# State products on 64x64 tiles, the turned queries on VectorE, fewer waits per claim, and new orders in an eight-core linear-attention sandwich

### What does this kernel compute?

```python
# six layers of causal linear attention: 16 heads of 8, 128 features, x is [4, 1024, 128]
phi(x)  = concat(exp(u - |x|^2/2), exp(-u - |x|^2/2)) * 16 ** -0.5     # u = x @ omega, x scaled
kv      = einsum('bhclm,bhcld->bhcmd', Kc, Vc)             # per chunk
kv_pre  = cumsum(kv, chunks) - kv                          # the state before the chunk
scores  = tril(einsum('bhcim,bhcjm->bhcij', Qc, Kc))
num     = einsum('bhcij,bhcjd->bhcid', scores, Vc) + einsum('bhcim,bhcmd->bhcid', Qc, kv_pre)
den     = scores.sum(-1) + einsum('bhcim,bhcm->bhci', Qc, ks_pre)
a       = (num / (den + 1e-6)) @ Wo + bo
h1      = layer_norm(out + a);  out = layer_norm(h1 + relu(h1 @ W1 + bf1) @ W2 + bf2)
# after the six layers: x + LN(out), three blocks of quantised low-rank linears with gelu, a last LN
```

### What was edited?

The state products take 64 rows by 64 columns of the array, with the state laid out over four heads and zeros kept for the heads that are not a row's own, so `attend_state` issues 16 products a task in place of 32. `add_state` masks a broadcast of the sums to 512 columns in place of 256, against a new table `columns_of_own_head`. The turned queries are written by VectorE in place of GpSimd. A claim waits once for each holder of its banks, and the scores no longer wait again for the logits that `scores` has waited for. The sums of task `it` (`attend_chunks`, `attend_state`) and half of the second feed-forward product move from the end of an iteration to the start of the next. The loads for the low-rank blocks go out one for each layer in place of four together. Bank assignments and the orders of all engines, in the steady part and in `end`, are new.

```diff
@@ claim
+            last = {}
             for bank, held in list(zip(banks_of(step, t), HELD_BEFORE[step, t]))[which]:
+                if held is not None and (step, held) != ("SC", ("LQK", t)):
+                    last[held, held[0] == "LQK" and bank in banks_of(*held)[-2:]] = bank
+            for (held, _), bank in last.items():
                 released(eng, bank, held)
@@ attend_state, PE
-                            for g in range(4):
-                                rg = slice(32 * g, 32 * g + 32)
+                            for g in range(2):
+                                rg = slice(64 * g, 64 * g + 64)
                                 for f in range(2):
-                                    at, to = CH * s + HALF * x, 32 * ((g + f) % 4)
-                                    ins = nc.tensor.matmul(attn_bank(f)[to:to + 32, at:at + HALF],
-                                                           SF[rg, buf, s, f, 32 * x:32 * x + 32],
+                                    at, to = CH * s + HALF * x, 64 * ((g + f) % 2)
+                                    ins = nc.tensor.matmul(attn_bank(f)[to:to + 64, at:at + HALF],
+                                                           SF[rg, buf, s, x, 2 * f:2 * f + 2, :].rearrange("p b c -> p (b c)"),
                                                            PQ[rg, buf, f, s, HALF * x:HALF * x + HALF],
                                                            start=False, stop=True, skip_group_check=True)
@@ layers, PE
                 def layers(it):
+                    if full_task(it - 3):
+                        second_product(it - 3, "W1a", (0, 1))
+                    if full_task(it - 1):
+                        attend_chunks(it - 1)
+                    if any_task(it):
+                        keys_by_token(it)
                     if full_task(it - 2):
                         h1_by_feature(it - 2)
-                    if any_task(it):
-                        keys_by_token(it)
+                    if full_task(it - 1):
+                        attend_state(it - 1)
...
                         key_values(it)
-                    if full_task(it):
-                        attend_chunks(it)
...
-                    if full_task(it - 2):
-                        second_product(it - 2, "W1a", (0, 1))
-                    if full_task(it):
-                        attend_state(it)
@@ add_state, DVE
-                    own = half("KV", t).rearrange("p (n a c) -> p n a c", a=2, c=SLOT)
-                    nc.vector.tensor_tensor(KVM[:, :].rearrange("p s f (x a c) -> p (s f x) a c", x=2, a=2), own,
-                                            PARM[:, :].unsqueeze(1).unsqueeze(3).to_broadcast([128, 4 * CPT, 2, SLOT]),
-                                            ALU.mult).then_inc(drained[banks_of("KV", t)[0]], 1)
+                    nc.vector.tensor_tensor(KVM[:, :].rearrange("p s x (f b) k -> p (s x f) b k", b=2),
+                                            half("KV", t).rearrange("p (n k) -> p n k", k=2 * SLOT).unsqueeze(2)
+                                            .to_broadcast([128, 4 * CPT, 2, 2 * SLOT]),
+                                            OWNC[:, :, :].unsqueeze(1).to_broadcast([128, 4 * CPT, 2, 2 * SLOT]), ALU.mult).then_inc(drained[banks_of("KV", t)[0]], 1)
@@ turn_phi_q, from GpSimd to VectorE
+                def turn_phi_q(t):
+                    dve.wait_ge(q_read, nth(t))
+                    attended(dve, t - 2)
+                    both = QE[:, t % 2].rearrange("p f (s h) x i -> p (f s) h (x i)", h=2)
+                    nc.vector.tensor_tensor(PQ[:, t % 2].rearrange("p f s q -> p (f s) q"), both[:, :, 0, :], both[:, :, 1, :],
+                                            ALU.add).then_inc(turned, 1)
@@ layers, DVE
+                    if full_task(it - 3):
+                        feed_forward_sum(it - 3)
                     if full_task(it - 2):
                         normalise_1(it - 2)
                     if full_task(it - 3):
-                        feed_forward_sum(it - 3)
                         statistics_2(it - 3)
...
                     if full_task(it):
+                        turn_phi_q(it)
                         mask(it, 0)
@@ layers, GpSimd
+                    if full_task(it - 3):
+                        h1_tokens(it - 3)
                     if full_task(it - 2):
                         layer_rstd_1(it - 2)
-                    if full_task(it - 3):
-                        h1_tokens(it - 3)
...
-                    if full_task(it):
-                        turn_phi_q(it)
@@ loads, SP
-                after_state(TASKS - 7)
-                sp.dma_start(QI[:, :, :], q_int).then_inc(q_in, 16)
-                sp.dma_start(QSB[:, :], q_scales_b).then_inc(q_in, 16)
-                sp.dma_start(LA[:, :, :], lora_a).then_inc(q_in, 16)
-                sp.dma_start(QB[:, :, :], q_bias[0].partition_broadcast(128)).then_inc(qb_in, 16)
+                    after_state(NBLK * l - 2)
+                    low_rank(l - 1)
```

More of the change, by code:

```diff
@@ L42 @@
 ITERATIONS = range(-1, LAST)
[L45 to L61, removed]
@@ new lines @@
+STEADY = [("AVM", 1, (4, 5)), ("KT", 0, (7,)), ("HT", 2, (6,)), ("SC", 0, (0, 1, 2, 3)), ("XD", 3, (6,)),
+          ("W1b", 2, (5,)), ("T", 1, (4,)), ("W1a", 2, (7,)), ("VP", -1, (6,)), ("QP", -1, (5,)), ("AT", 1, (4,)),
+          ("KP", -1, (7,)), ("W2", 2, (6,)), ("WO", 1, (4,)), ("KV", 0, (5,)), ("LQK", -1, (0, 1, 2, 3))]
+END = [("AVM", L2, (4, 5)), ("KT", L3, (7,)), ("HT", L1, (6,)), ("T", L2, (4,)), ("SC", L3, (0, 1, 2, 3)),
+       ("W1a", L1, (7,)), ("AT", L2, (4,)), ("XD", L0, (6,)), ("W1b", L1, (5,)), ("WO", L2, (4,)), ("KV", L3, (1,)),
+       ("AVM", L3, (4, 5)), ("W2", L1, (7,)), ("HT", L2, (6,)), ("KP", P0, (3,)), ("W1b", L2, (7,)), ("T", L3, (4,)),
+       ("VP", P0, (5,)), ("W1a", L2, (1,)), ("AT", L3, (4,)), ("XD", L1, (0,)), ("WO", L3, (4,)), ("W2", L2, (7,)),
+       ("LQK", P0, (2, 3)), ("HT", L3, (1,)), ("KT", P0, (3,)), ("KP", P1, (4,)), ("VP", P1, (7,)), ("KV", P0, (6,)),
+       ("W1b", L3, (5,)), ("XD", L2, (4,)), ("LQK", P1, (2, 3)), ("W1a", L3, (4,)), ("QP", O0, (1,)),
+       ("KP", O0, (6,)), ("W2", L3, (5,)), ("LQK", O0, (0, 1, 2, 3)), ("VP", O0, (4,)), ("KT", P1, (7,)),
+       ("XD", L3, (5,)), ("SC", O0, (0, 1, 2, 3)), ("KT", O0, (7,)), ("KP", O1, (5,)), ("QP", O1, (6,)),
+       ("KV", P1, (4,)), ("KV", O0, (5,)), ("LQK", O1, (0, 1, 2, 3)), ("AVM", O0, (4, 5)), ("VP", O1, (6,)),
+       ("T", O0, (5,)), ("SC", O1, (0, 1, 2, 3)), ("KT", O1, (6,)), ("AT", O0, (4,)), ("KV", O1, (6,)),
+       ("WO", O0, (7,)), ("AVM", O1, (4, 5)), ("T", O1, (4,)), ("HT", O0, (6,)), ("RANK", O1, (2,)),
+       ("AT", O1, (7,)), ("W1a", O0, (5,)), ("WO", O1, (7,)), ("W1b", O0, (6,)), ("W2", O0, (6,)), ("HT", O1, (7,)),
+       ("W1b", O1, (4,)), ("WEFF0", O1, (5,)), ("W1a", O1, (7,)), ("W2", O1, (4,)), ("WROWS", O1, (6,)),
+       ("WEFF1", O1, (7,)), ("WEFF2", O1, (7,)), ("WFOLD", O1, (7,))]
@@ L226, in sandwich @@
         SM = sb("scores_masked", [128, 4, 2, CPT, 2, HALF])
-        SF = sb("state", [128, 2, CPT, 2, 2 * 2 * SLOT])
-        KVM = sb("kv_of_own_head", [128, CPT, 2, 2 * 2 * SLOT])
+        SF = sb("state", [128, 2, CPT, 2, 2 * 2, 2 * SLOT])
+        KVM = sb("kv_of_own_head", [128, CPT, 2, 2 * 2, 2 * SLOT])
+        OWN4 = sb("head_of_four", [128, 4])
+        OWNC = sb("columns_of_own_head", [128, 2, 2 * SLOT])
         OS = sb("attn_num_den", [128, 2, CPT, CH])
@@ L428, in column, with half_sums @@
             return COL[:, COLUMNS[name] + n:COLUMNS[name] + n + 1]
+        def half_sums(ap, h):
+            slots = ap.rearrange("p x b (a c) -> p b x a c", a=2)
+            first = slots[:, :, h, 0, :]
+            return bass.AP(first.tensor, first.offset, [first.ap[0], first.ap[1], [SLOT + 8 * SLOT * (1 - 2 * h), 2], first.ap[2]])
         def half_slots(ap, h):
@@ L448, in after_state, with low_rank @@
                     sp.wait_ge(state_step, 4 * t + 2)
+                def low_rank(n):
+                    if n == 0:
+                        sp.dma_start(QI[:, :, :], q_int).then_inc(q_in, 16)
+                    if n == 1:
+                        sp.dma_start(QSB[:, :], q_scales_b).then_inc(q_in, 16)
+                    if n == 2:
+                        sp.dma_start(LA[:, :, :], lora_a).then_inc(q_in, 16)
+                    if n == 3:
+                        sp.dma_start(QB[:, :, :], q_bias[0].partition_broadcast(128)).then_inc(qb_in, 16)
                 tokens(0)
@@ L558, in key_values @@
                         for f in range(2):
-                            at = CH * s + 64 * f
+                            sums = half("KV", t).rearrange("p (s x f c) -> p s x f c", s=CPT, x=2, f=2)[:, s, :, f, :]
                             for g in range(4):
-                                ins = nc.tensor.matmul(half("KV", t)[32 * g:32 * g + 32, at:at + 64],
```

(44 more changed lines are left out.)

96 lines of the change are left out of this document (45 added, 51 removed).

### Where does the old version spend its time?

One profiled execution on the slowest core, in us unless ns is written; L12 is line 12 of the kernel. 1 busy time (PEld: TensorE's weight loads), 2 busy tenths in 40 slices (PEclk: granted clock), 3 DMA queues, 4 the chain that ended last, 5 costly groups with the idle time before them and its releaser, 6 DMA issues.

```text
span 343.9 us, 16776 instructions; the slowest of 8 cores (338.2 to 343.9 us)
## 1 busy us (share of the span) xinstructions
PE 309.4 (90%) x7187; PEld 262.7 (76%) x7187; DVE 243.0 (71%) x591; ACT 213.6 (62%) x463; POOL 181.8 (53%) x247
## 2 busy tenths in 40 slices
PE   6978899999999999999998999997699998788994
PEld 5856778888878888887886878886578876568883
DVE  6368488778787678777877777876287758746865
ACT  2545776867865866875785785685366676445240
POOL 4524548555666564666663765654366536135432
PEclk9899999999999999999999999999899999999999
DMA  7220200021001022001022001015200000000000
GB/s 132 88 73 25 66 4 13 25 65 62 7 4 34 2 65 66 2 5 34 4 64 66 4 3 34 8 60 130 92 4 3 5 0 4 2 4 2 1 2 31
DMA packets 4636, 11.09 MB, mean 32 GB/s; under 512 B 652, under 2 KB 2004, under 8 KB 4564
## 3 DMA queue, kind: packets, MB, share of 16 engines
q1 hardware_dynamic: 4032, 9.66, 9.2%
q10 hardware_dynamic: 532, 0.37, 0.9%
HBM read 9.76 MB, written 0.26 MB: 29 GB/s over the span
## 4 chain that ended last, share of the span: by engine, by line
PE 67%; DVE 16%; issue 8%; POOL 3%; ACT 2%; DMA 2%; ACTq 0%; POOLq 0%; DVEq 0%
PE banks L674 11%; PE banks L507 6%; PE banks L604 6%; PE banks L654 6%; PE banks L611 5%; PE banks L596 5%; DVE state L1432 5%; PE banks L528 5%; PE banks L573 4%; PE banks L544 3%; PE banks L661 3%; PE banks L620 3%; DVE x_normed_cur L1426 2%; DVE ln_stats L1304 2%; PE banks L561 2%
## 5 line engine op out<-in xcount | busy, mean ns | idle before, releaser
L1373 DVE TENSOR_TENSOR scores_masked<-banks,causal 128x1024 f32<-128x1024 f32 x44 | 53.5, 1222 | 21.4 <-PE banks L507 20.7
L674 PE MATMUL banks<-w_ffn,ff_feat 128*128 128x128 f32 x352 | 50.0, 286 | 1.1 <-ACT ff_feat L1134 1.1
L674 PEld LDWEIGHTS banks<-w_ffn,ff_feat 128*128 128x128 f32 x352 | 42.5, 191 | 9.3 <-issue 6.5
L1072 ACT ACTIVATE phi_k<-banks 128x512 f32<-128x512 f32 x24 | 14.3, 597 | 51.6 <-PE banks L596 51.6
L1134 ACT ACTIVATE ff_feat<-banks,tables_by_feature 128x256 f32<-128x256 f32 x88 | 36.7, 477 | 6.1 <-PE banks L661 4.6
L1050 ACT ACTIVATE lines_squares<-banks,b_qk 128x256 f32<-128x256 f32 x92 | 36.2, 476 | 6.6 <-PE banks L578 6.1
L1770 POOL TENSOR_TENSOR ln_rstd<-ln_var_eps,minus_half 128x2 f32<-128x2 f32 x22 | 15.4, 700 | 44.4 <-DVE ln_var_eps L1398 44.2
L1432 DVE TENSOR_TENSOR state<-state,kv_of_own_head 128x64 f32<-128x64 f32 x90 | 36.1, 401 | 3.1
L507 PE MATMUL banks<-phi_q_by_parity,phi_k 32*64 32x128 f32 x1408 | 29.9, 284 | 8.3 <-issue 7.5
L1774 POOL TENSOR_TENSOR ln_rstd<-ln_var_eps,minus_half 128x2 f32<-128x2 f32 x22 | 15.5, 703 | 38.3 <-DVE ln_var_eps L1406 38.2
L1797 POOL TENSOR_TENSOR phi_q_turned<-phi_q_by_parity 128x512 f32<-128x512 f32 x22 | 28.1, 1279 | 13.3 <-ACT phi_q_by_parity L1064 13.3
(11 more groups left out here) (157 smaller groups left out, 781.6 us busy)
## 6 DMA issues: line engine op xcount, KB each, us to landing
w_ffn<-packed_w_ffn SPq DMA_DIRECT2D x6, 512.0 KB, 3.9
layer_rows<-packed_layer_rows SPq DMA_DIRECT2D x5, 512.0 KB, 3.9
w_attn<-packed_w_attn SPq DMA_DIRECT2D x5, 256.0 KB, 2.6
x_in_tok<-x SPq DMA_DIRECT2D x4, 128.0 KB, 6.9
q_int<-packed_q_int SPq DMA_DIRECT2D x1, 384.0 KB, 5.9
lora_a<-packed_lora_a SPq DMA_DIRECT2D x1, 384.0 KB, 8.3
q_bias_rows<-packed_q_bias SPq DMA_DIRECT2D x1, 384.0 KB, 8.3
layer_rows<-packed_layer_rows SPq DMA_DIRECT2D x1, 320.0 KB, 8.2
```

The lines of the kernel that those rows point to most:

```text
L674: ins = nc.tensor.matmul(chunks("W2", t)[:, s, :], Y[:, t % 2, f, CH * s:CH * s + CH], WD[:, l, f, :], start=(first and s == 0 and f == ti ...
L1373: nc.vector.tensor_tensor(SM[:, 2 * pair:2 * pair + 2].rearrange("p g f s a i -> p (g f s a) i"), P[:, 2 * pair:2 * pair + 2, :].rearrange ...
```

### How long did it take before?

| what | value |
|---|---|
| median of 3 runs | 347.91 us (347.11 to 348.51) |
| the profiled execution | 345.73 us, span of its slowest core 343.9 us (338.2 to 343.9 us over the cores) |
| granted TensorE clock of the cores | 0.985 to 0.999 of full speed |
| PE busy | 309.4 us (90%), 7187 instructions |
| VectorE (DVE) busy | 243.0 us (71%), 591 instructions |
| ScalarE (ACT) busy | 213.6 us (62%), 463 instructions |
| GpSimd (POOL) busy | 181.8 us (53%), 247 instructions |
| chain that ended last | PE 67%, DVE 16%, issue 8%, POOL 3%, ACT 2%, DMA 2% |

### Faster or slower?

Faster: a run takes 5.5% less time than it did.

| | before | after |
|---|---|---|
| median | 347.51 us (4 runs) | 328.1 us (4 runs, 326.81 to 328.64) |
| ratio | | 0.9446, 95% interval 0.9419 to 0.9472 |
| spans of the cores | 338.2 to 343.9 us | 321.4 to 326.4 us |
| first scores start, median of the cores | 14.1 us | 13.3 us |
| a task, first to twentieth scores, over 19 | 12.71 us | 11.78 us |

The account below looks back on a forecast made before the run. The prediction took TensorE to bound the steady part, with VectorE second. State products, gaps and waits, VectorE's charge, and loads with the new end summed as 347.9 - 5 - 2 + 2 - 1 = 342 us, range 335 to 349 us.

Parts of the forecast that it names:

- the gaps and waits of TensorE's stream: Before logits and scores: fewer waits and earlier masked scores may close a third of a 0.32 us gap; 2 us gained.
- the spread loads with the new end: Low-rank loads and new order of the end: 1 us gained, as they act where TensorE is least full.
- VectorE's added work: Turned queries about 0.65 us, wider state mask about 0.3 us: VectorE about 10.7 us of a 12.4 us task.
- The state products: TensorE's group in each task: 0.50 to 0.58 us for 0.78, some 5 us gained over 22 tasks.
- The charge of 2 us for the norms: Layer norms wait longer behind VectorE, GpSimd answers sooner for their reciprocal roots: 2 us net lost.
- The way to the other side: At state sums and norms before the next transpose, TensorE waits 0.5 us in 22 tasks: 351 us; slower by over 0.5%: 0.16.

### Why the forecast had the direction and missed the size

The forecast was 342.0 us, 335 to 349; the kernel took 328.1 us. The direction was right. The sum was short by 14 us: it gave 2 us to the gaps and waits of TensorE's stream and 1 us to the spread loads with the new end, which were worth far more, charged 2 us for VectorE's added work, whose larger part was a gain in the finished kernel, and added its terms as if each paid by itself.

**The main cause.** The kernel became faster because two things came together: half as many state products (16 a task on 64x64 tiles for 32 on 32x32 tiles), and an order of the engines in which TensorE waits little for VectorE. Apart from these, four loads for the last blocks are spread and no longer arrive in one burst, and the turned queries on VectorE added a little. With one part of the finished kernel put back as it was, the old orders and banks cost 18.1 us (346.2 us), the 32x32 tiles 11.9 us (340.0), the turn on GpSimd 3.5 us (331.6), one wait for each bank 1.6 us (329.7), unresolved. With one part alone put into the old kernel, the 64x64 tiles lost 1.2 us, the merged waits lost 3.4 us, the spread loads gained 5.4 us, and the new orders together with the spread loads 4.3 us, no more than the loads by themselves. The tiles and the orders are complements: neither has a gain of its own. The loads were not put back in the finished kernel, so their worth there is not shown. Nor was it separated how much of the smaller differences comes from where in the stream a stop happens to fall: with the merged waits alone a stop of 2 us stood in the serial end.

**Why they need each other.** Under the old orders the state products came last in the iteration, and right behind them TensorE transposed the normed h1 (the first layer norm's output) that VectorE had just made. In the old kernel 0.12 us passed in between; with the tiles alone 0.43 us, and with everything but the orders 0.50 us: TensorE came there sooner and VectorE did not. The orders gave VectorE time as well: with the tiles alone 384 of its 720 additions for the state on eight cores ran beside GpSimd's two operations that put gain and bias on h1 and took 587 ns on average, for 292 ns with GpSimd idle; in the finished kernel 70 of 720 did. Under the new orders the products with the masked scores and the keys' transposes also stand ahead of the transposes of h1: between logits and h1 TensorE has 2.7 us of work (1.09 + 1.03 + 0.59 us in the finished kernel) for 1.9 us before (1.09 + 0.78 us), and these transposes start with no gap. But the new orders with 32x32 tiles only swapped the waits for stops of the stream, 7.9 to 9.3 us a core between 50 and 235 us where the old kernel had 6.1; halving the state products brought them to 2.7 us.

**What the stops are, and the step that failed.** A stop is a gap of over 0.25 us inside a group of TensorE's products with no semaphore at its end. The forecast named one, of 0.32 us in the middle of the logits, called it unexplained, and gave it and the waits on banks together 0.1 us a task, 2 us. That is the step that failed. In the traces the stops fell from 0.42 to 0.18 us a task, 5.3 us in 22 tasks, and the waits on banks have little part in it: merging them alone left the stops at 6.0 us a core for 6.1. The stops sit inside groups of short products. TensorE's instructions come in blocks of 16 KB: the instruction queue moved 0.95 MB in 58 packets in every kernel with the larger number of state products, and 52 packets in every kernel with the smaller. Of the 82 stops of over 0.35 us, 50 to 250 us on the eight cores of the old kernel, 95 in a hundred end 1.30 to 1.65 us behind the landing of the last block, median 1.42 us, where a block lands about every 5 us; in the finished kernel there are 31, nine in ten of them in the same band. So TensorE, as far as this regularity shows, ran dry of instructions where many short products stand together. With each of the 64x64 state products cut in two, the number was as before, and stops (7.2 us) and time (346.5 us) were back: the stops go by the number of products, not by the mask or the layout. Of that time some 11 us are the longer group itself (1.12 us for 0.62 in 22 tasks). The page "Runtime: NRT & Kernel Launch" of the Trainium skill, section "Instruction fetch mechanics", says that the instructions are refilled in 16 KiB blocks of 256 through a queue of their own and calls the cost of crossing a block mostly hidden. The block size agrees (58 packets and 0.95 MB). The hiding holds for most blocks: of 313 that landed between 50 and 250 us on the old kernel's cores, 82 were followed by a stop, and the measurement decides for those.

**The state products.** The forecast took 0.50 to 0.58 us for the group, from 16 key-value products in 0.58 us, and 5 us in all, on the ground that the time follows the number more than the size. The group took 0.62 us for 0.78; from its first product to the next group's it was 0.20 us less, 4.4 us in 22 tasks, so this term was nearly right. The ground was half right: a product took 39 ns on a 64x64 tile for 24 ns on a 32x32 tile, so half as many took four fifths of the time. What the change was worth to the kernel was not this term, but 11.9 us under the new orders and less than nothing under the old.

**The loads.** They had 1 us together with the new end. Spread alone they gave 5.4 us. The trace of the old kernel had shown it: with four loads (1.3 MB) under way TensorE stood for 4.27 us, and the granted clock from 236 to 250 us was 0.88; with the loads spread it stood for 0.98 us there and the clock was 1.00. The forecast went by shares over 140 us, which hide such a place. The new end gave nothing: 85.7 us from the twentieth scores on, for 85.6.

**VectorE.** Its new work was priced right, 0.73 us for the turn (0.65 forecast) and 0.26 us more for the mask (0.3). But from 100 to 240 us it came to 9.8 us a task (115.2 us of 140, tasks of 11.9 us) for 9.7 before, and not to 10.7, in part because its additions for the state took 349 ns for 401. The charge of 2 us for the norms that wait behind it had the wrong sign in the finished kernel: with the turn back on GpSimd it took 331.6 us. Where that time goes stays open, and under the old orders the turn was not tried by itself.

**The way to the other side** that the forecast named was that VectorE's added work makes TensorE wait 0.5 us more a task and the kernel end at 351 us. It was the right rival at the wrong place. TensorE did wait 0.5 us more a task for the two norms, but only where the orders were the old ones (with the tiles alone 0.3 us ahead of h1 and 0.2 us ahead of the next layer's input), and there the kernel ended at 348.2 us.

### What carries over to other kernels?

Where one engine is the limit and its stream is full of short instructions, look for gaps inside a group that no semaphore explains, and compare them with the landings of the instruction queue; fewer and larger products can then be worth more than their own duration, and a burst of loads can cost TensorE time as well. Where two engines are close to the limit, a cut on one pays only together with an order that gives the other slack: price such parts as a pair, and test each by leaving it out of the whole as well as alone, as the one alone says little.

### What did the runs show of the hardware?

- TensorE's stops inside groups of short products ended 1.4 us (median) behind the landing of a 16 KB instruction block and lasted 0.4 to 1.3 us in the old kernel from 50 to 235 us, and 2.5 to 4.5 us when 1.3 MB of loads moved at the same time.
- A float32 product on a 64x64 tile took 35 ns with 32 moving columns and 39 ns with 64; on a 32x32 tile with 64 columns 24 ns (0.78 us for 32). The page "TensorEngine Tiling (Array Packing)" of the Trainium skill, section "Instruction Overhead", says that each matmul has an overhead of about 60 cycles, so that one with fewer columns than that takes as long. That halving the columns saves little agrees. The size cannot be read off here: a product is two matmul instructions in the trace, so the halved ones follow each other every 17.5 ns, 42 cycles of the 2.4 GHz clock, which is the pace of products on several tiles and not the time of one.
- VectorE's additions for the state (128x128, float32) took 292 ns with GpSimd idle and 587 ns on average beside GpSimd's elementwise operations of 128x256, in the old kernel with the tiles alone changed.
- With only the waits on banks merged, 85 semaphore instructions fewer, the kernel took 3.4 us more: a stop of 2 us stood in its serial end, and the granted clock of the last 45 us was 0.91 for 0.97.
